# The end block's barrier without a drain of GpSimd

## The chip, the cores and the metric

The kernel runs on one core of a Trainium2 chip. The metric is device time in microseconds (us), the median over executions. The core's engines are TensorE (PE in the profile, its weight loads PEld), VectorE (DVE), ScalarE (ACT), GpSimd (POOL) and SyncE (SP). Each has an instruction queue of its own, and a sequencer that runs the small control instructions (a "q" behind the engine's name in a row: POOLq, SPq). Engines order each other through semaphores.

## What is computed

One transformer layer on `x` of shape (8, 512, 128) in float32: differential attention with 16 heads and 8 key/value heads, then a feed-forward layer with 8 experts of which each token uses one, each followed by a residual sum and a layer norm. Cut to what matters:

```python
x = _layernorm(x + attn(x))          # q, k with rope; two causal softmaxes per head
                                     # attn1 - lambda * attn2, rms norm, @ Wo
x = _layernorm(x + ffn(x))
# ffn: route = softmax(x @ router_w + router_b); the expert is argmax(route)
#      y = silu(x @ w1[e][:, :512]) * (x @ w1[e][:, 512:]) @ w2[e];  out = y * max(route)
return x
```

## The kernel before

The whole program is one block (`nc.Block()`, L454) with a function for each engine. Each function writes out its engine's instructions in order, and every order between engines is a semaphore that the code names.

Attention runs in 32 pairs-of-heads steps (8 batches times 4) with two more phases to empty the pipeline. The tokens of each batch are then sorted by expert into `x_sorted` in device memory. After the attention comes the expert stage: slots of up to 256 sorted rows, in order. For each slot SP loads rows and weights, PE transposes the rows and makes the two products, ACT and DVE make the gate, DVE adds the residual and takes the layer norm's statistics (`mix`), POOL takes the inverse root (`spread`, L1316), ACT normalises, and POOL writes the rows back to their places in the result (`scatter`). A scatter is one indirect DMA for each 128 rows of the slot, from `ynorm` to `out_dram`, with row numbers from `row_u` (L1306). It is issued by POOL itself, and it adds 16 to one of two semaphores `s_outs` when it has landed. The last two slots are normalised on DVE (`last_rows_out`, L1735) and not on ACT.

The last thing that each engine's function does matters here. POOL ends with the scatters of the last two slots. SP ends with two waits, one on each of the semaphores that the scatters add to, so that SP gets to the end of its function only when every row of the result has landed:

```python
for par in range(2):
    sp.wait_ge(s_outs[par], outs_before(NSLOT, par))    # L656, L657
```

Behind the functions stands what leaving the block adds: a barrier of all five engines. The profile gives its instructions the line L217, which is a line of a helper and not of the kernel. Each of PE, DVE, ACT and SP has a DRAIN (its sequencer waits for its engine) that adds 1 to a semaphore called "gather" here, and behind it an EVENT_SEMAPHORE that waits for a semaphore called "release". POOL has a DRAIN, then an EVENT_SEMAPHORE that waits until gather is 4, then an EVENT_SEMAPHORE that adds 4 to release. A barrier of the same make stands at the start of the program (L1860).

Of the kernel before, what the change touches and what calls it, by code (L numbers as in the profile page):

```python
# [214 lines left out]
def build(nc, xT, x, wq, wv, wo, lam, rms, router_w, router_b, w12, c_rope, c_sign, c_ident, c_mask, c_tri, c_iota,  # L215
          c_rows, c_pad, out):
    with ExitStack() as ctx:  # L217
# [233 lines left out]
        s_last = sem("s_last")  # L451
        s_outs = [sem("s_outs0"), sem("s_outs1")]

        block = ctx.enter_context(nc.Block())  # L454


        RT_STEPS = 12
# [1409 lines left out]
```

## Time and profile before

| | us |
|---|---|
| median of 3 runs | 610.83 |
| lowest, highest run | 608.61, 611.09 |
| span of the profiled execution | 609.5 |

The span goes from the first to the last instruction of the profiled execution; no other time is given for it, so its own time is taken to be its span. PE is busy for 93% of the span, DVE for 82%, ACT for 70% and POOL for 55%. In the page's 40 slices (15.2 us each) every engine thins out in the last one. Instructions of a sequencer (DRAIN, EVENT_SEMAPHORE, branches) do not count as busy, and the timeline does not list them; they are found by asking for their line.

### The profile page before, as it was taken

The page shows a single profiled execution, that of the slowest core. Times are in us where ns is not written, and L with a number is a line of the kernel's source. Part 1 is how long each engine was busy: PE and PEld are TensorE (multiplying, and loading weights), DVE is VectorE, ACT ScalarE, POOL GpSimd, SP SyncE. Part 2 cuts the span into 40 slices and gives each one's busy share as a digit, 9 for nine tenths or more (in the row PEclk, how much of TensorE's full clock was granted, in tenths as well). Part 3 has the DMA queues.
Part 4 walks back from the last instruction along what each step waited for, and adds up shares of the span by engine and source line. Part 5 has one row for each costly group of instructions (what it writes and reads, how often), then busy time and mean ns, then how long its engine had stood idle before and what let it go on. Part 6 is the DMA issues. An engine that isn't in the chain of part 4 may idle for free.

```text
span 609.5 us, 30827 instructions
## 1 busy us (share of the span) xinstructions
PE 566.8 (93%) x12925; PEld 339.9 (56%) x12925; DVE 502.4 (82%) x1250; ACT 427.9 (70%) x903; POOL 333.7 (55%) x569
## 2 busy tenths in 40 slices
PE   5499999999999999999999999999999899999992
PEld 1245454555554555455455445545555588899992
DVE  4477898998999899899989989999994878866673
ACT  4004788998888898889888878989789635344441
POOL 5322033773577397737757773943564215765584
PEclk9555799999999999999999999999899999999997
DMA  3603313321331332134123323411102882888510
GB/s 113 182 6 110 100 36 80 108 61 33 100 106 42 96 97 79 50 87 119 35 67 85 109 58 79 112 43 52 51 8 81 275 300 67 274 284 278 189 55 22
DMA packets 44083, 62.85 MB, mean 103 GB/s; under 512 B 13436, under 2 KB 35196, under 8 KB 43800
## 3 DMA queue, kind: packets, MB, share of 16 engines
q1 hardware_dynamic: 38888, 54.31, 30.5%
q0 software_dynamic: 2416, 5.08, 2.3%
q8 instruction: 102, 1.67, 1.1%
q10 hardware_dynamic: 2640, 1.48, 0.9%
q14 instruction: 37, 0.30, 0.2%
HBM read 42.79 MB, written 21.65 MB: 106 GB/s over the span
## 4 chain that ended last, share of the span: by engine, by line
PE 51%; DVE 19%; POOL 15%; issue 6%; DMA 4%; ACT 2%; POOLq 0%; SPq 0%; DVEq 0%; ACTq 0%
DVE mr L1414 14%; PE bank L756 12%; PE bank L689 8%; PE bank L892 7%; PE bank L671 7%; PE bank L907 3%; PE bank L767 3%; POOL x_all L1247 3%; PE bank L773 2%; PE bank L708 2%; PE bank L799 2%; PE bank L809 1%; DMA out_dram<-ynorm,row_u 1%; PE bank L818 1%; POOL out_dram L1306 1%
## 5 line engine op out<-in xcount | busy, mean ns | idle before, releaser
L1414 DVE TENSOR_REDUCE mr<-bank 128x8 f32<-128x512 f32 x576 | 363.4, 681 | 46.1 <-PE bank L689 43.5
L963 ACT ACTIVATE work<-bank 128x512 f32<-128x512 f32 x576 | 313.4, 600 | 56.5 <-PE bank L708 50.4
L756 PE MATMUL bank<-work,v_aug 128*32 128x256 f32 (+6 forms) x2560 | 172.8, 370 | 0.0
L689 PE MATMUL bank<-kd,qd 24*64 24x192 bf16 (+7 forms) x2048 | 172.4, 297 | 0.0
L708 PE MATMUL bank<-qd,kd 27*64 27x320 bf16 (+7 forms) x2048 | 161.5, 288 | 0.0
L671 PEld LDWEIGHTS bank<-bits 32*64 32x64 bf16 x4608 | 79.4, 105 | 142.0 <-DVE mr L1414 65.0
L671 PE MATMUL bank<-bits 32*64 32x64 bf16 (+2 forms) x4608 | 135.2, 213 | 20.3 <-DMA kd<-qk_parts 10.6
L756 PEld LDWEIGHTS bank<-work,v_aug 128*32 128x32 f32 x2560 | 62.4, 110 | 58.4 <-issue 22.6
L1157 POOL CAST msplit<-mt 128x32 bf16<-128x32 f32 x32 | 6.8, 211 | 119.8 <-DVE mt L1424 119.8
L689 PEld LDWEIGHTS bank<-kd,qd 24*64 24x64 bf16 x2048 | 69.4, 112 | 0.0
L708 PEld LDWEIGHTS bank<-qd,kd 27*64 27x64 bf16 x2048 | 65.8, 109 | 0.0
L1083 ACT ACTIVATE sa<-bank 128x256 f32<-128x256 f32 (+1 forms) x92 | 30.3, 348 | 37.7 <-PE bank L892 29.8
L1259 POOL DMA_INDIRECT x_sorted<-x_all,pos_u x32 | 31.9, 995 | 33.1 <-DVE pos_u L1504 25.6
L1306 POOL DMA_INDIRECT out_dram<-ynorm,row_u x39 | 39.4, 1011 | 11.2 <-issue 8.9
L1127 POOL TENSOR_TENSOR xr<-xt_s,rope 128x512 f32<-128x512 f32 x28 | 34.7, 1269 | 9.4 <-DMA xt_s<-in_xT 9.4
L1747 DVE TENSOR_TENSOR u_s<-sa,bank 128x256 f32<-128x256 f32 (+1 forms) x92 | 32.0, 375 | 8.4 <-ACT sa L1083 7.9
L892 PE MATMUL bank<-xr,work 128*128 128x256 f32 (+1 forms) x192 | 37.1, 346 | 0.2 <-DVE xr L1703 0.2
L892 PE MATMUL bank<-xr,wbuf 128*128 128x256 f32 (+1 forms) x176 | 35.5, 353 | 1.8 <-DVE xr L1703 0.8
L892 PEld LDWEIGHTS bank<-xr,work 128*128 128x128 f32 x192 | 31.2, 191 | 3.4 <-DVE xr L1703 0.4
L892 PEld LDWEIGHTS bank<-xr,wbuf 128*128 128x128 f32 x176 | 29.1, 191 | 5.5 <-DVE xr L1703 1.1
L1065 ACT ACTIVATE ynorm<-ymix,shift,rstd 128x128 f32<-128x128 f32 x37 | 16.4, 487 | 21.9 <-DMA out_dram<-ynorm,row_u 21.7
L1316 POOL TENSOR_TENSOR rstd<-var,half 128x2 f32<-128x2 f32 (+1 forms) x23 | 15.5, 672 | 17.8 <-DVE var L1729 17.3
(204 smaller groups left out, 712.0 us busy)
## 6 DMA issues: line engine op xcount, KB each, us to landing
qk_parts<-parts SPq DMA_DIRECT2D x91, 128.0 KB, 2.7
work<-in_w SPq DMA_DIRECT2D x12, 768.0 KB, 6.4
wbuf<-in_w SPq DMA_DIRECT2D x11, 768.0 KB, 6.7
kd<-qk_parts SPq DMA_DIRECT2D x64, 96.0 KB
qd<-qk_parts SPq DMA_DIRECT2D x62, 96.0 KB
x_sorted<-in_c_pad SPq DMA_DIRECT2D x9, 390.0 KB, 4.5
xr<-x_sorted SPq DMA_DIRECT2D x16, 130.0 KB, 3.4
xt_s<-in_xT SPq DMA_DIRECT2D x8, 256.0 KB
```

The lines of the kernel that those rows point to most:

```text
L671: pe.matmul(bk[L * c:L * c + L, :].rearrange("p (n t) -> p n t", t=L)[:, first:first + step * (wide - 1) + 1:step, cols], unit_h[lo:lo + L ...
L689: m = pe.matmul(bk[L * c:L * c + L, cols], qd[lo:lo + KROWS, s % 2, second, c, L * n:L * n + L], kd[lo:lo + KROWS, s % 2, second, c, 0:key ...
L708: m = pe.matmul(bk[L * c:L * c + L, cols], kd[lo:lo + KROWS + MAXROWS, s % 2, second, c, L * n:L * n + L], qd[lo:lo + KROWS + MAXROWS, s % ...
L756: m = pe.matmul(pv_b[32 * t:32 * t + 32, lo:hi], v_aug[:, vb, kv + v, kb, :], prob[:, pos, r, lo - back:hi - back], start=piece == 0, stop ...
L892: m = pe.matmul(banks[f][:, h * SLOT:h * SLOT + P * WIDE[j]], w_slots[j % WRING][:, h * FFN + f * P:h * FFN + (f + 1) * P], xst[:, n % 2, ...
L963: nc.scalar.activation(prob[:, pos, r, :], st_b[no % ST_RING][:, :], ACT.Exp, scale=HD ** -0.5).then_inc(s_sfree, 1)
L1083: nc.scalar.activation(sa[:, f, 0:P * WIDE[j]], banks[f][:, 0:P * WIDE[j]], ACT.Silu).then_inc(s_silu, 1)
L1127: nc.gpsimd.tensor_tensor(xr[:, i, :], xt_s[:, :], rope[:, i, :], ALU.mult).then_inc(s_xr, 1)
L1259: nc.gpsimd.indirect_dma_start(out=x_sorted, out_offset=bass.IndirectOffsetOnAxis(pos_u[:, n:n + 1], 0), in_=x1_all[:, n, :], in_offset=None)\
L1306: nc.gpsimd.indirect_dma_start(out=out, out_offset=bass.IndirectOffsetOnAxis(row_u[:, j, a:a + 1], 0), in_=ynorm[:, j % 2, a, :], in_offse ...
L1414: V.tensor_reduce(mr[:, s % 2, u % 2, i, i:i + NB], nat_b[no % NAT_RING][:, :].rearrange("p (n t) -> p n t", t=L), AX.X, ALU.max)\
L1747: V.tensor_tensor(u_s[:, j % 2, f, 0:cols], sa[:, f, 0:cols], banks[f][:, SLOT:SLOT + cols], ALU.mult)\
```

## The change

```diff
-        block = ctx.enter_context(nc.Block())
+        block = ctx.enter_context(nc.Block(no_gpsimd_drain=True))
```

It changes the barrier at the block's end and nothing else: on all five engines every instruction ahead of that barrier is the same, in the same order. In the barrier, POOL's DRAIN is gone; POOL keeps its two EVENT_SEMAPHOREs. PE, DVE, ACT and SP keep their DRAINs, but these no longer touch a semaphore. Behind each of the four DRAINs stands a new EVENT_SEMAPHORE that adds the 1 to gather, and behind it the EVENT_SEMAPHORE that waits for release, as before. So the end block has 11 instructions before and 14 after:

| engine | before | after |
|---|---|---|
| PE, DVE, ACT, SP, each | DRAIN (adds to gather), EVENT_SEMAPHORE (waits for release) | DRAIN, EVENT_SEMAPHORE (adds to gather), EVENT_SEMAPHORE (waits for release) |
| POOL | DRAIN, EVENT_SEMAPHORE (waits for gather), EVENT_SEMAPHORE (adds to release) | EVENT_SEMAPHORE (waits for gather), EVENT_SEMAPHORE (adds to release) |

The barrier at the program's start (L1860) is not changed.

## Rows read from the trace of the kernel before

**Rows 1.** The page: its span and its engines' busy time.
```profile
span 609.5 us, 30827 instructions
PE 566.8 (93%) x12925; PEld 339.9 (56%) x12925; DVE 502.4 (82%) x1250; ACT 427.9 (70%) x903; POOL 333.7 (55%) x569
```

**Rows 2.** Busy time by window at the end; (x) counts instructions.
```profile
core 0: us, PE busy (x) PEld busy (x) DVE busy (x) ACT busy (x) POOL busy (x), PEclk, DMA share, GB/s
...
595.00:600.00 5.00, 3.21 (x29) 3.02 (x27) 3.82 (x18) 1.83 (x6) 3.52 (x6) 1.00 0.07 28
600.00:605.00 5.00, 0.00 (x0) 0.00 (x0) 0.76 (x3) 0.00 (x0) 2.54 (x4) 0.81 0.10 38
605.00:609.50 4.50, 0.00 (x0) 0.00 (x0) 0.00 (x0) 0.00 (x0) 0.00 (x0) 0.50 0.00 0
```

**Rows 3.** The closing barrier (L217): duration ns min/median/max, first and last start.
```profile
L217 POOLq EVENT_SEMAPHORE  x2: 17/17/17, 609.3 to 609.4; - x2
L217 ACTq DRAIN  x1: 528/528/528, 597.0 to 597.0; - x1
L217 PEldq DRAIN  x1: 1188/1188/1188, 597.1 to 597.1; - x1
L217 DVEq DRAIN  x1: 374/374/374, 600.8 to 600.8; - x1
L217 POOLq DRAIN  x1: 8120/8120/8120, 601.2 to 601.2; - x1
L217 SPq COMPARE_BRANCH  x1: 41/41/41, 604.4 to 604.4; - x1
L217 SPq DRAIN  x1: 7/7/7, 604.6 to 604.6; - x1
L217 SPq EVENT_SEMAPHORE  x1: 17/17/17, 609.4 to 609.4; - x1
...
L217 PEldq EVENT_SEMAPHORE  x1: 51/51/51, 609.5 to 609.5; - x1
```

**Rows 4.** POOL's timeline, last rows: start, us, what, idle before.
```profile
599.43 1.25 POOL L1316 TENSOR_TENSOR rstd<-var,half 128x1 f32<-128x1 f32 x2
600.86 1.03 POOL L1306 DMA_INDIRECT out_dram<-ynorm,row_u  x1 [0.18 <-issue]
602.20 0.96 POOL L1306 DMA_INDIRECT out_dram<-ynorm,row_u  x1 [0.30 <-issue]
```

**Rows 5.** SP's waits in the last 15 us: total, times, longest.
```profile
SPq L657 <- DMA out_dram<-ynorm,row_u: 13.6, 1, 13.6
SPq L217 <- PEq L217: 4.9, 1, 4.9
SPq L217 <- DMA out_dram<-ynorm,row_u: 1.2, 1, 1.2
```

**Rows 6.** The chain that ended last, two of its last pieces.
```profile
587.43 2.21 DMA out_dram<-ynorm,row_u
...
601.89 1.26 POOLq L217
```

**Rows 7.** The opening barrier (L1860), columns as in rows 3.
```profile
L1860 POOLq EVENT_SEMAPHORE  x2: 17/17/17, 0.5 to 0.6; - x2
...
L1860 POOLq DRAIN  x1: 169/169/169, 0.3 to 0.3; - x1
...
L1860 SPq EVENT_SEMAPHORE  x1: 17/17/17, 0.7 to 0.7; - x1
...
L1860 PEldq EVENT_SEMAPHORE  x1: 51/51/51, 0.7 to 0.7; - x1
```

## The prediction

> **What bounds the kernel now.** The page says that PE is busy for 93% of a span of 609.5 us [rows 1], so over the whole kernel PE is the engine to look at. The change does not touch PE, nor anything else until every engine has finished its own instructions. So the share of busy time says nothing here, and only the end of the span counts.
>
> The view by windows [rows 2] shows that end. From 595 to 600 us the engines still work. From 600 to 605 us DVE has 0.76 us of work left and POOL 2.54 us. From 605 to 609.5 us no engine runs anything, and the DMA share is 0.00. So 4.5 us at the end of the span hold no work and no transfer. They must be a wait, and since only sequencer instructions are left, it must be a wait in the barrier.
>
> The barrier's own line shows which one [rows 3]. ACT reached its DRAIN at 597.0 us, PE at 597.1 (1.19 us long), DVE at 600.8 (0.37 us long) and SP at 604.6 (7 ns long). POOL's DRAIN began at 601.2 us and took 8.12 us, so it ended at 601.2 + 8.1 = 609.3 us. Behind it come POOL's two EVENT_SEMAPHOREs at 609.3 and 609.4, and the last instruction of all, PE's EVENT_SEMAPHORE, at 609.5. SP's waits say the same from the other side [rows 5]: in the barrier it waited 4.9 us. The releaser named there is PE's sequencer, but PE had drained by 598.3 us; the engine that came last is POOL.
>
> What did POOL still have to do? Its last instruction, the last scatter, ran from 602.20 to 603.16 us [rows 4]. SP's last wait for a scatter ended at its branch at 604.4 us [rows 3], so the rows were in memory by then: 2.2 us after the scatter's start, as an earlier one took 2.21 us [rows 6]. From 604.4 to 609.3 us POOL's DRAIN runs on with nothing beside it that the trace shows. One warning on the chain of waits: it names POOL's sequencer at L217 as its last piece, but with 1.26 us from 601.89 [rows 6]; it stops at the last instruction of an engine, at 603.2 us, and leaves the 6.3 us behind that out.
>
> **The change part by part.** The sum is made at the end of the span.
>
> Removed: POOL's DRAIN. POOL's sequencer then comes to its wait for gather when its last scatter is handed on, at 601.2 us, where the DRAIN began; at the latest it comes there at 603.2, when that scatter ends. Both are ahead of SP, whose DRAIN is at 604.6. So the barrier's last arrival moves from POOL at 609.3 to SP at 604.6: 4.7 us earlier. The arrivals ahead of it (PE 598.3, DVE 601.2, ACT 597.5) do not matter. SP's own arrival does not move, because what it waits for, the landing of the last scatter, does not depend on the DRAIN, which stands behind the scatter.
>
> Added: one EVENT_SEMAPHORE on each of PE, DVE, ACT and SP. Those of PE, DVE and ACT lie beside SP's wait; 3 us are there to hide them. SP's is on the path. Its kind takes 17 ns on SP [rows 3], and POOL's two, one behind the other, start 0.1 us apart [rows 3, 7]. I take 0.1 us. The bounds are 0.02 us (the instruction alone) and 0.2 us (the step from SP's branch at 604.4 to its DRAIN at 604.6).
>
> Newly on the path: the hop of SP's increment to POOL. Before, POOL was last and read a count that was already full. The nearest row is the hop the other way, from POOL's second EVENT_SEMAPHORE at 609.4 to SP's at 609.4 and PE's at 609.5: between 0 and 0.1 us. I take 0.05.
>
> Kept: the way from POOL's first EVENT_SEMAPHORE to the end. It is 609.3 to 609.5 at the close, and 0.5 to 0.7 in the opening barrier [rows 7]: 0.2 us both times, the same before and after.
>
> The new end is 604.6 + 0.1 + 0.05 + 0.2 = 604.95 us, against 609.5. The sum is **4.55 us less**; with the bounds, between 4.3 and 4.7. That is 0.75% of the span. What ends the kernel then is the landing of the last scatter.
>
> [...]
>
> **From the span to the time.** The profiled span, 609.5 us, lies inside the three runs (608.61 to 611.09) and 1.3 us under their median. I take the saving off the median: 610.83 - 4.55 = 606.3 us. About 0.5% (3 us) is what a measurement of this kernel can tell from no change; its three runs lie 2.5 us apart. The saving is over that, though not by much.
>
> **The rivals.**
>
> *The wait moves behind the span and is still counted.* Whatever POOL does between 604.4 and 609.3 us may have to be done before the execution counts as over, and then only the place of the wait changes: 610.8 us. For it speaks that nothing in the trace tells why POOL needs 6.1 us after its last instruction, and that work which is not waited for is not gone. Against it speaks that the median is 1.3 us over the span and the lowest run 0.9 us under it, so the time seems to count little beyond the span; there is hardly room for the end of POOL to be watched from outside.
> [...]
>
> *The wait stays in the barrier.* POOL's EVENT_SEMAPHORE may itself not pass until POOL's leftover work is done, so that the change does not do what it says: 609.5 + 0.1 of span, 610.9 us. Against it: in the opening barrier POOL's DRAIN took 169 ns beside its memsets and the EVENT_SEMAPHORE followed at 0.5 us [rows 7], and here it followed within 0.1 us of the DRAIN's end. Neither shows it in front of unfinished work, so this isn't excluded.
>
> *Slower: the leftover is paid at the start.* An execution may find POOL with the leftover of the one before it, and wait for it in the opening barrier, where POOL's DRAIN is unchanged and all five engines stand behind it. That DRAIN took 0.17 us [rows 7]. If it took the whole 8.12 us of the one that was removed, it would cost 7.95 us against 4.55 saved: 610.83 + 3.4 = 614.2 us. If only the 4.9 us past the last landing were left, it would be 611.2 us. It ends slower by over 0.5% only from an opening DRAIN of about 7.8 us on. The leftover would also need to outlive the pause between two executions, and no row speaks for that.
>
> **How the numbers follow.** The forecast, that the barrier closes on SP, has a chance of 0.74. The wait behind the span has 0.16, the wait that stays in the barrier 0.06, and the wait at the start 0.04, of which half would stay within 0.5%. If the forecast holds, the measured difference still falls under 0.5% now and then, since runs scatter by 0.4% and the saving is 0.75%: I put 0.07 of the chance there. That gives faster 0.67, the same 0.07 + 0.16 + 0.06 + 0.02 = 0.31, slower 0.02. The likeliest case's own range is the lowest run less 4.7 us, 603.9, to the highest less 4.3, 606.8, with half a microsecond on both sides for a new draw of runs: 603.4 to 607.3. The range over the cases reaches up to the unchanged median, 610.8.
>
> **What would show it.** In the profile after, L217 should have no POOL DRAIN, POOL's two EVENT_SEMAPHOREs should start at about 604.8 and 604.9, and the span should end at about 604.95, 0.5 us behind SP's branch. SP's wait in the barrier should fall from 4.9 us to about 0.3. The opening barrier should still end at 0.7 us. Everything ahead of 600 us should be as before, apart from scatter. The prediction is wrong if POOL's EVENT_SEMAPHORE starts well behind SP's increment (the wait stayed), if the opening DRAIN is long, or if the span shrinks by 4.5 us and the time does not (the wait is counted outside).

## The result and the profile after

| us | before | after |
|---|---|---|
| median of 5 runs | 609.53 | 605.52 |
| lowest, highest | 608.61, 611.09 | 604.63, 606.63 |
| span of the profiled execution | 609.5 | 604.6 |

The ratio after to before is 0.9932, with a 95% interval of 0.9909 to 0.9954. That is 0.7% faster, or 4.1 us, with an interval of 2.8 to 5.5 us.

The closing barrier's line after the change answers to [rows 3]; the columns are the duration in ns (min/median/max) and the first and last start:

```profile
L217 ACTq EVENT_SEMAPHORE  x2: 17/17/17, 597.2 to 604.5; - x2
L217 PEldq EVENT_SEMAPHORE  x2: 51/51/51, 598.1 to 604.5; - x2
L217 DVEq EVENT_SEMAPHORE  x2: 21/21/21, 600.9 to 604.5; - x2
L217 SPq EVENT_SEMAPHORE  x2: 17/17/17, 604.3 to 604.5; - x2
L217 POOLq EVENT_SEMAPHORE  x2: 17/17/17, 604.4 to 604.5; - x2
...
L217 SPq COMPARE_BRANCH  x1: 41/41/41, 604.1 to 604.1; - x1
L217 SPq DRAIN  x1: 7/7/7, 604.3 to 604.3; - x1
```

POOL's DRAIN is gone. The other engines have two EVENT_SEMAPHOREs each: the new one right behind their DRAIN (597.2 on ACT, 598.1 on PE, 600.9 on DVE, 604.3 on SP), and the one that waits for release, at 604.5. The order of the last instructions is SP's branch at 604.1, SP's DRAIN and increment at 604.3, POOL's two EVENT_SEMAPHOREs at 604.4 and 604.5, all others at 604.5, end at 604.6. The barrier closes 0.5 us behind SP's branch; before it was 609.5 - 604.4 = 5.1 us.

The trace keeps with each of these rows the numbers of the semaphores that it waits for and changes; gather is 96 and release is 97. The names and counts are those of the program:

| row | before | after |
|---|---|---|
| DRAIN of ACT, PE, DVE, SP | adds to 96 (597.0, 597.1, 600.8, 604.6) | none |
| their first EVENT_SEMAPHORE | there is none | adds to 96 (597.2, 598.1, 600.9, 604.3) |
| POOL's DRAIN | none (601.2) | there is none |
| POOL's first EVENT_SEMAPHORE | waits for 96 (609.3) | waits for 96 (604.4) |
| POOL's second | adds to 97 (609.4) | adds to 97 (604.5) |
| the last EVENT_SEMAPHORE of the four | waits for 97 (609.4 on SP, 609.5 on ACT, PE, DVE) | waits for 97 (604.5) |

In both traces POOL's wait starts within 0.1 us of what came last ahead of it: before, the end of its own DRAIN at 601.2 + 8.1 = 609.3; after, SP's increment at 604.3.

How long a DRAIN lasts differs between the engines. The last instructions of PE, ACT and DVE in the kernel before:

```profile
596.20 2.01 PE L907 MATMUL bank<-wbuf,u_s 128*128 128x128 f32 x16
596.95 0.49 ACT L1065 ACTIVATE ynorm<-ymix,shift,rstd 128x128 f32<-128x128 f32 x1 [0.27 <-POOL shift L1321]
600.76 0.36 DVE L1735 TENSOR_SCALAR ynorm<-ymix,bag,rstd 128x128 f32<-128x128 f32 x1 [0.36 <-POOL rstd L1316]
```

They end at 598.21, 597.44 and 601.12; the DRAINs, begun ahead of that, end at 598.3, 597.5 and 601.2 [rows 3], each within 0.1 us of its engine's last instruction. SP, for which the timeline lists none, has a DRAIN of 7 ns. POOL's ends 6.1 us behind its last instruction.

SP's waits in the last stretch (us in total, times, longest) answer to [rows 5]:

```profile
SPq L657 <- DMA out_dram<-ynorm,row_u: 13.6, 1, 13.6
SPq L217 <- DMA out_dram<-ynorm,row_u: 1.2, 1, 1.2
SPq L217 <- PEq L217: 0.2, 1, 0.2
```

The first two, the waits for the scatters' landing, are what they were. The wait in the barrier fell from 4.9 to 0.2 us. The last window answers to the last two of [rows 2]; there is no stretch without work left beyond the landing of the last scatter:

```profile
core 0: us, PE busy (x) PEld busy (x) DVE busy (x) ACT busy (x) POOL busy (x), PEclk, DMA share, GB/s
...
600.00:604.60 4.60, 0.00 (x0) 0.00 (x0) 0.40 (x2) 0.00 (x0) 2.33 (x3) 0.53 0.07 29
```

Of the 4.9 us between the two spans, 5.1 - 0.5 = 4.6 lie in the barrier. The other 0.3 us came earlier: SP's branch is at 604.1 and not at 604.4. Spans of the changed kernel alone differ by more than that from run to run (602.9 to 604.8), so nothing is made of it.

### The profile page after: what moved, and what is told of

Read it like the earlier page. It is cut to its first block, busy times and chain, and to the rows that moved or that the text cites. A ratio compares the mean times of both kernels' runs of the same rounds, so it can differ in the third digit from the quotient of the medians.

```text
span 604.6 us, 30830 instructions
## 1 busy us (share of the span) xinstructions
PE 565.1 (93%) x12925; PEld 339.0 (56%) x12925; DVE 502.4 (83%) x1250; ACT 428.1 (71%) x903; POOL 334.0 (55%) x569
## 3 DMA queue, kind: packets, MB, share of 16 engines
q0 software_dynamic: 2416, 5.08, 2.4%
## 4 chain that ended last, share of the span: by engine, by line
PE 50%; DVE 21%; POOL 15%; issue 7%; DMA 4%; ACT 2%; SPq 0%; POOLq 0%; ACTq 0%; DVEq 0%
DVE mr L1414 14%; PE bank L756 12%; PE bank L689 7%; PE bank L892 7%; PE bank L671 7%; PE bank L907 3%; PE bank L767 3%; POOL x_all L1247 3%; PE bank L773 2%; PE bank L708 2%; PE bank L799 1%; PE bank L809 1%; POOL out_dram L1306 1%; DMA out_dram<-ynorm,row_u 1%; PE bank L818 1%
```

## Experiments

Two questions were open: whether the removed DRAIN alone brought the gain, and what makes POOL's DRAIN last 6.1 us past POOL's last instruction. The traces of before and after can't answer the second one. In this section "last instruction" means the last one that POOL itself ran, as its timeline lists it, and a scatter has landed when its rows are in memory and its semaphore says so. All runs but the first have a single time, so they are read by their traces.

**The DRAIN put back, in the changed kernel.**

```diff
             scatter(NSLOT - 2)
             scatter(NSLOT - 1)
+            pool.drain()
```

> The changed kernel with one DRAIN put back at the end of POOL's function, so that POOL drains but the barrier keeps its new form (increments by EVENT_SEMAPHORE, the block's own POOL DRAIN left out). Theory: the removed DRAIN alone held the barrier. Then this DRAIN ends about 4.9 us behind SP's branch, the barrier closes about 5.1 us behind it, and the time goes back to that of before, 609 to 610 us (ratio 0.998 to 1.002). Rival: the new form of the barrier brought the gain. Then the barrier closes 0.5 us behind SP's branch all the same and the time stays near 605.5 (ratio 0.993).

Measured over 12 runs: ratio to the kernel before 1.001, interval 0.9973 to 1.0047 (medians 611.8 and 611.45 us; the 17 runs of the kernel before were taken anew, on the same chip as these 12). The DRAIN's own line, and POOL and SP in the barrier:

```profile
L1342 POOLq DRAIN  x1: 8120/8120/8120, 600.0 to 600.0; - x1
L217 POOLq EVENT_SEMAPHORE  x2: 17/17/17, 608.1 to 608.2; - x2
L217 SPq COMPARE_BRANCH  x1: 41/41/41, 603.3 to 603.3; - x1
```

The DRAIN has the same 8120 ns as in [rows 3]. It ends at 608.1, 4.8 us behind SP's branch, and the barrier closes 0.2 us later: 5.0 us behind the branch, where it was 5.1 before. The new form of the barrier is there, the gain is not. So the DRAIN was the gain, the whole of it as far as the trace and an interval of 0.4% to either side tell, and the rival falls.

**POOL waits for the landing ahead of its DRAIN, in the kernel before.**

```diff
             scatter(NSLOT - 2)
             scatter(NSLOT - 1)
+            for par in range(2):
+                pool.wait_ge(s_outs[par], outs_before(NSLOT, par))
```

> The kernel before, in which POOL waits on the scatters' two semaphores, as SP does, ahead of the block's end, so that its DRAIN begins only when every row has landed, at about 604.4 us. Three theories of what the DRAIN waits for. If it waits for something that the landing sets off by itself (a fixed time behind the last landing), it still ends 4.9 us behind the landing, and the span stays at 609.5. If the DRAIN's work begins with the DRAIN (8.1 us of its own), the span grows to about 612.8. If POOL only has to see that its transfers are done, the DRAIN ends within 0.3 us and the span is about 605.

The barrier's line:

```profile
L217 POOLq EVENT_SEMAPHORE  x2: 17/17/17, 609.7 to 609.8; - x2
...
L217 POOLq COMPARE_BRANCH  x1: 43/43/43, 603.4 to 603.4; - x1
L217 POOLq DRAIN  x1: 6119/6119/6119, 603.5 to 603.5; - x1
L217 SPq DRAIN  x1: 7/7/7, 603.5 to 603.5; - x1
```

None of the three theories fits as it was put. The DRAIN begins at 603.5 with every row landed and takes 6.12 us, neither 4.9 nor 8.1 nor 0.3. But 6.1 us is what [rows 3, 4] leave between the end of POOL's last scatter (602.20 + 0.96 = 603.16) and the DRAIN's end (601.2 + 8.12 = 609.3). There the DRAIN had begun before the scatter ended; here the last scatter ended at 601.14 + 0.96 = 602.1 us, and the 1.4 us that POOL then waited for the landing took nothing off. So the 6.1 us count from the DRAIN's start or from the end of POOL's last instruction, whichever is later, and not from the landing: DMAs in flight are not what the DRAIN waits for here. What goes on in the 6.1 us no view shows. The span was 609.9 us.

**The same, with POOL kept busy behind the landing.** As above, and then 12 memsets of a tile of its own, one behind the other:

```diff
+            for n in range(12):
+                wait(pool, s_idle, n)
+                pool.memset(idle[:, :], 0.0).then_inc(s_idle, 1)
```

> As the run in which POOL waits for the landing, and then 12 memsets of a small tile of its own, each waiting for the one before, some 6 to 9 us of POOL work, ahead of the block's DRAIN. If the leftover runs on by itself behind the landing, it is over by then and the DRAIN takes under 0.5 us. If the DRAIN does it, or begins it, the DRAIN takes as long as in the run without the memsets, and the span grows by the memsets.

POOL's last two timeline rows (start, us, what, idle before), and its DRAIN:

```profile
598.78 0.95 POOL L1308 DMA_INDIRECT out_dram<-ynorm,row_u  x1 [0.30 <-issue]
601.04 6.92 POOL L1348 MEMSET idle<- 128x512 f32 x12 [1.31 <-DMA out_dram<-ynorm,row_u]
L217 POOLq DRAIN  x1: 6682/6682/6682, 607.4 to 607.4; - x1
```

The last memset ends at 608.0 and the DRAIN at 607.4 + 6.7 = 614.1, again 6.1 us behind it, though the rows had landed 7 us before (SP's branch is at 601.0). The leftover does not run on by itself, neither beside the memsets nor in the 1.31 us of waiting ahead of them. The DRAIN starts it.

**DRAINs in five earlier places, in the changed kernel.** One ahead of POOL's first DMA (L1265), one right behind its first three (L1267), and one each in the pipeline's loop in phase 2 (L1303), behind the first sort (L1301) and in phase 15 (L1305):

```diff
             pool.wait_ge(s_vzero, 3)
+            pool.drain()
             write_part(pool, 0, 1, 0, s_early)
+            pool.drain()
...
+                    if b == 0:
+                        pool.drain()
+                    if (g, t) == (2, 6):
+                        pool.drain()
+                    if (g, t) == (15, 2):
+                        pool.drain()
```

> The changed kernel with five POOL DRAINs in earlier places: ahead of POOL's first DMA, right behind its first three DMAs (the parts of k), in phase 2 (some 25 us later), right behind the first batch's four scatters into x_sorted, and three phases later with no POOL DMA between. Theory that a DRAIN is long only where POOL's own DMAs are in flight: short (under 0.3 us), long (3 us and more), short, long, short. Rival that it is long once POOL has issued any DMA, whether landed or not: short, long, long, long, long. Rival that it is the closing place that makes it long: all short.

The five lines, each long or short, and the POOL instruction that bears on it (with the time to landing for the two DMAs):

```profile
L1265 POOLq DRAIN  x1: 41/41/41, 6.8 to 6.8; - x1
6.08 0.70 POOL L1119 MEMSET v_aug<- 64x128 f32 x2
L1267 POOLq DRAIN  x1: 4672/4672/4672, 13.2 to 13.2; - x1
L523 POOL DMA_DIRECT2D qk_parts<-parts x1: 530/530/530, 13.6 to 13.6; - x1
DMA to landing us min/median/max: 4.0/4.0/4.0
L1303 POOLq DRAIN  x1: 1257/1257/1257, 57.6 to 57.6; - x1
57.64 1.15 POOL L1146 TENSOR_TENSOR parts<-rest,parts 128x512 bf16<-128x512 f32 x1
L1301 POOLq DRAIN  x1: 5838/5838/5838, 196.2 to 196.2; - x1
199.03 0.96 POOL L1259 DMA_INDIRECT x_sorted<-x_all,pos_u  x1 [0.31 <-issue]
DMA to landing us min/median/max: 2.8/2.8/2.8
L1305 POOLq DRAIN  x1: 422/422/422, 233.1 to 233.1; - x1
233.14 0.32 POOL L1209 TENSOR_TENSOR ss<-floor,sum 128x64 f32<-128x64 f32 x1
```

Where POOL has issued no DMA since its DRAIN before (L1265, L1303, L1305), the DRAIN ends within 0.1 us of the end of the POOL instruction beside it or just ahead of it (6.08 + 0.70 = 6.78 against 6.8 + 0.04 = 6.84, 57.64 + 1.15 = 58.8 against 57.6 + 1.26 = 58.9, 233.14 + 0.32 = 233.46 against 233.1 + 0.42 = 233.5). Behind the first sort, with four DMAs, it ends at 196.2 + 5.8 = 202.0 or 202.1; the fourth landed 2.8 us behind 199.03, at 201.8 or 201.9. Behind the first three DMAs it is the same: the DRAIN ends at 13.2 + 4.7 = 17.9, and the third DMA, begun at 13.6, landed 4.0 us later, at 17.6. So in both places the DRAIN ends with the landing, 0.2 or 0.3 us behind it. "Short, long, short, long, short" came out, but the closing DRAIN of the run in which POOL waits for the landing is long with every row landed, which that theory does not give. One difference between these places is the number of DMAs since the last DRAIN: 3 and 4 here, 74 at the close (the first 3, 32 into `x_sorted`, 39 scatters). At 6.12 / 74 that is 83 ns each. The next three runs test that number, and the fourth tests a rival to it.

**37 DMAs: the scatters of all slots but the last two left out, in the kernel before.**

```diff
             def scatter(j):
 
+                if j < LAST:
+                    return
```

(and the counts that are waited for cut to match). It leaves out 37 of the 39 scatters, so most rows of the result are not written.

> The kernel before, with the scatters of all slots but the last two left out, so that most rows of the result are not written. POOL then issues 37 DMAs in all, not 74; the last two and the closing DRAIN are as before. Theory from the runs so far: the DRAIN has work of its own for each DMA that POOL issued since its DRAIN before, 6.12 us for 74 = 83 ns each, and begins it when POOL's last instruction has ended. Then it ends 37 x 0.083 = 3.1 us behind that instruction. Rival: a fixed 6.1 us once many DMAs were issued. Then it is 6.1 us again.

```profile
L217 POOLq DRAIN  x1: 5122/5122/5122, 600.0 to 600.0; - x1
601.10 0.95 POOL L1308 DMA_INDIRECT out_dram<-ynorm,row_u  x1 [0.30 <-issue]
```

The DRAIN ends at 605.1, the last scatter at 602.05: 3.1 us, as the theory gave. The theory of a fixed cost falls.

**43 DMAs: one more DRAIN ahead of the last sort, in the kernel before.**

```diff
+            pool.drain()
             pool.wait_ge(s_rstd, 2 * B - 1)
```

> The kernel before, with one more POOL DRAIN between the attention's loop and the last sort, when POOL has issued 31 DMAs. Theory (83 ns for each DMA since the last DRAIN): the DRAIN in the middle takes up to 31 x 0.083 = 2.6 us behind POOL's instruction before it, and the closing one, with 43 DMAs, ends 3.6 us behind POOL's last instruction. If a fixed cost, or one that counts all DMAs of the program, is right, the closing one ends 6.1 us behind it.

The DRAIN in the middle with the POOL row that ends ahead of it, then the closing DRAIN with its own:

```profile
L1324 POOLq DRAIN  x1: 6612/6612/6612, 479.3 to 479.3; - x1
481.92 0.96 POOL L1259 DMA_INDIRECT x_sorted<-x_all,pos_u  x1 [0.30 <-issue]
L217 POOLq DRAIN  x1: 5576/5576/5576, 600.2 to 600.2; - x1
601.26 0.96 POOL L1306 DMA_INDIRECT out_dram<-ynorm,row_u  x1 [0.30 <-issue]
```

The closing DRAIN ends at 605.8, 3.6 us behind 602.2, as expected: an earlier DRAIN takes its DMAs off the account. The one in the middle, with 31 DMAs, ends 3.0 us behind the POOL instruction before it, at 485.9, where 2.6 us was expected: a miss, 97 ns for each DMA. This trace gives no landing for the DMAs ahead of it, but the queue of POOL's DMAs moved its last packet by 484.3 us, 1.6 us ahead of the DRAIN's end. Behind the first sort, where the DRAIN did end with the landing, that distance was 0.7 us (201.3 to 202.0). So the landing hardly explains the miss, and its cause stays open. The barrier now closes 606.0 - 603.5 = 2.5 us behind SP's branch, not 5.1. The single time was 607.83 us, beside 609.86 in one run of the kernel before on the same chip; runs of one kernel differ by as much, so the gain is read from the barrier alone.

**72 and 2 DMAs: one more DRAIN ahead of the last two slots, in the kernel before.**

```diff
             scatter(LAST - 1)
+            pool.drain()
             spread(NSLOT - 2)
```

> The kernel before, with one more POOL DRAIN behind the scatter of the last slot but two, so that the closing DRAIN has two DMAs to account for. Theory: the DRAIN in the middle ends 72 x 0.083 = 6.0 us behind POOL's instruction before it and holds up the last two slots; the closing one waits for the landing and ends 0.2 us behind it, some 1.5 us behind POOL's last instruction, so that the barrier closes within 0.6 us of SP's branch. Fixed cost: the closing one ends 6.1 us behind POOL's last instruction as before.

```profile
L1338 POOLq DRAIN  x1: 7882/7882/7882, 598.0 to 598.0; - x1
598.97 0.96 POOL L1306 DMA_INDIRECT out_dram<-ynorm,row_u  x1 [0.30 <-issue]
606.05 1.09 POOL L1316 TENSOR_TENSOR rstd<-var,half 128x1 f32<-128x1 f32 x2 [6.12 <-issue]
...
608.66 0.96 POOL L1306 DMA_INDIRECT out_dram<-ynorm,row_u  x1 [0.30 <-issue]
L217 POOLq DRAIN  x1: 3384/3384/3384, 607.6 to 607.6; - x1
L217 SPq COMPARE_BRANCH  x1: 41/41/41, 610.9 to 610.9; - x1
```

The DRAIN in the middle ends at 605.9, 6.0 us behind the scatter that ended at 599.93, and POOL's next instruction waits 6.12 us; the view puts this down to "issue", since it knows no releaser. The closing DRAIN ends at 607.6 + 3.4 = 611.0, 0.1 us behind SP's branch. With two DMAs to account for it costs the barrier almost nothing: the span ends at 611.3, 0.4 us behind the branch. But this place lies on the path. The work of the last two slots waits for the DRAIN in the middle, and SP's branch moved from 604.4 to 610.9; the single time was 613.10 us.

**Half the rows, in the kernel before.** Each scatter carries its first 64 rows alone, so half of the result is not written.

```diff
-                    ... IndirectOffsetOnAxis(row_u[:, j, a:a + 1], 0), in_=ynorm[:, j % 2, a, :] ...
+                    ... IndirectOffsetOnAxis(row_u[0:P // 2, j, a:a + 1], 0), in_=ynorm[0:P // 2, j % 2, a, :] ...
```

> The kernel before, with each of the 39 scatters of the result cut to its first 64 rows, so that half of the result is not written. The DMAs stay 74; the rows that POOL's indirect DMAs carry fall from 71 x 128 = 9088 to 32 x 128 + 39 x 64 = 6592. If the DRAIN's work goes by the DMA, it ends 6.1 us behind POOL's last instruction. If it goes by the row, it ends 6592 / 9088 of that behind it, 4.4 us.

The DRAIN, POOL's last row, and the queue of POOL's DMAs (packets, MB, share):

```profile
L217 POOLq DRAIN  x1: 7972/7972/7972, 603.3 to 603.3; - x1
604.21 0.90 POOL L1306 DMA_INDIRECT out_dram<-ynorm,row_u  x1 [0.30 <-issue]
q0 software_dynamic: 2416, 3.81, 1.9%
```

The DRAIN ends at 611.2 or 611.3, 6.1 us behind 605.11, so the DRAIN's length does not go by the row or the byte (3.81 MB against 5.08 before). The packets stayed 2416, so "for each DMA" and "for each packet" are not told apart.

The DRAINs side by side:

| DRAIN | POOL's DMAs since its DRAIN before | end of DRAIN behind POOL's last instruction, us |
|---|---|---|
| before, closing | 74 | 6.1 |
| DRAIN put back | 74 | 6.1 |
| landing waited for | 74 | 6.1 (from its own start) |
| memsets behind the landing | 74 | 6.1 |
| half the rows | 74 | 6.1 |
| ahead of the last two slots | 72 | 6.0 |
| one ahead of the last sort, closing | 43 | 3.6 |
| last scatters only | 37 | 3.1 |
| one ahead of the last sort, that one | 31 | 3.0 |
| behind the first sort | 4 | 2.0 (the landing) |
| behind POOL's first DMAs | 3 | 3.7 (the landing) |
| ahead of the last two slots, closing | 2 | 1.4 (the landing) |

From 37 to 74 DMAs it grows by 3.0 us, 81 ns each. The DRAIN with 31 is out of this line.

## Why the prediction was right

**What bounds the end.** Right: POOL's DRAIN, alone. Putting it back gives the time of before, 1.001 with an interval of 0.9973 to 1.0047.

**The sum.** The barrier's last arrival, moved from POOL at 609.3 to SP at 604.6, was put at 4.7 us, with 0.15 us off for the new EVENT_SEMAPHORE and the hop. Both were right within 0.1: SP's increment came in the same tenth as its DRAIN (604.3), POOL's first EVENT_SEMAPHORE at 604.4, the end at 604.6. The tail shrank by 4.6 us against the 4.55 forecast. The three EVENT_SEMAPHOREs that were to lie beside SP's wait did so (597.2, 598.1, 600.9). The lower bound of the sum does not come out of its own terms: 604.6 + 0.2 + 0.1 + 0.2 = 605.1, which is 4.4 us less and not 4.3. Nothing hangs on it.

**The time.** Forecast 606.3, measured 605.52. That the two lie only 0.8 us apart is in part luck, since two misses go against each other. The saving was taken off a median of 610.83 over three runs, which is 609.53 over five: 1.3 us too high. The saving itself was forecast at 4.55 us, and the medians differ by 4.0: 0.5 us too much. The ratio gives 4.1, with 4.55 inside its interval.

**From the span to the time.** Here a step was loose. The text took the profiled span as that execution's own time and read from the runs that the time counts "little beyond the span". The runs of the changed kernel, which have both, show nearly a constant: 606.36 for a span of 604.6, 604.63 for 602.9, so 1.7 to 1.8 us more than the span. In the 17 runs of the kernel before that were taken with the DRAIN put back it is 1.8 to 1.9. So it cancels in the difference, to 0.1 us or so. (It is not the same for every kernel: 2.1 us in the run with the last scatters only.)

**The rival behind the span.** It falls by the same numbers. If the wait had moved behind the span and were counted, the changed kernel's time would lie over 6 us above its span, and not 1.7 to 1.8. The wait did not move to where the time would count it. Whether an execution leaves something undone, and who pays for it then, the profile does not show.

**The rival in the barrier.** It falls: POOL's EVENT_SEMAPHOREs passed at 604.4 and 604.5, so they do not wait for the leftover.

**The rival at the start.** It falls: the opening DRAIN still takes 169 ns after the change, as in [rows 7]:

```profile
L1860 POOLq DRAIN  x1: 169/169/169, 0.3 to 0.3; - x1
```

**Where the prediction had nothing.** It said that the trace does not tell why POOL needs 6.1 us, and counted only where the DRAIN ended. The runs supply what it goes by: about 82 ns for each DMA that POOL issued since its last DRAIN (37 to 74 of them; the one with 31 took 97), counted from the DRAIN's start or from the end of POOL's last instruction, whichever is later. What is done in that time, and whether it is POOL, its sequencer or its DMA queue that does it, no run shows. So the end of POOL's last row did not tell where its DRAIN ends (1.4 to 6.1 us later at the close of these runs); only the DRAIN's own row did, and that row is what the sum went by.

## What to carry to other kernels

When a span ends in a stretch in which no engine and no DMA is busy, ask for the barrier's own line: the chain of waits and the busy shares leave sequencer instructions out. A POOL DRAIN behind many DMAs issued by POOL is not free (6.1 us for 74 of them here), and where another engine already waits for these DMAs to land, as SP does here, the change is worth a run: without the DRAIN the barrier closed 0.5 us behind SP's branch and not 5.1. The cost went by the count of POOL's DMAs since its last DRAIN (3.1 us for 37, 3.6 for 43, 6.0 for 72, 6.1 for 74): set it against the span (4.6 us of 609.5 here). Where the barrier has to keep its DRAIN, an earlier one at a place where POOL has time can take DMAs off the account: with one ahead of the last sort the closing DRAIN ended 3.6 us behind POOL's last instruction instead of 6.1. At a place on the path it moved the cost there: with one ahead of the last two slots POOL's next instruction waited 6.12 us, and SP's branch came at 610.9 us and not at 604.4. Barriers inside a loop, and more than 74 DMAs, were not run.

## What was not expected

- The closing DRAIN cost 81 to 83 ns for each of POOL's DMAs since the last DRAIN (37 to 74 of them), whether or not they have landed: with every row landed it still took 6119 ns.
- The cost was not worked off before the DRAIN. It was whole, 6.1 us, behind 7 us of memsets that followed the landing, and DMAs issued over 100 us earlier still counted at the close: taking the first 31 DMAs off the account with an earlier DRAIN shortened the end by 2.5 us.
- With few DMAs (3 and 4), the DRAIN ended with the landing instead, 0.2 or 0.3 us behind it.
- The DRAIN ahead of the last sort took longer than the count gives, 97 ns for each of 31 DMAs, and nothing on record says why.
- The five added DRAINs in the attention did not show in the time: that single run took 604.77 us, where the changed kernel's runs took 604.63 to 606.63.
